# A graph kernel's second node maps: the next pair's transposes placed ahead of the current pair's products

**Trace summary.** How to read it: one execution, slowest core, us unless ns; L and a number is a source line. 1 busy time by engine, 2 the same in 40 slices (tenths; PEclk the granted TensorE clock), 3 DMA queues, 4 the chain that set the end, 5 groups by cost and what they waited for, 6 DMA issues and landing times. The chain is left out here.

```text
span 11326.0 us, 204311 instructions
## 1 busy us (share of the span) xinstructions
PE 9443.0 (83%) x46445; PEld 6944.5 (61%) x46445; DVE 8688.5 (77%) x27690; ACT 4335.3 (38%) x15456; POOL 8154.9 (72%) x7158
## 2 busy tenths in 40 slices
PE   8677888788888788787878888888879999999977
PEld 4377777777777777777766566565654444444435
DVE  0866666666666666666679999999958999999966
ACT  3000000000000000000027777777725777777742
POOL 0188888888888888888867777777735777777743
PEclk9966666666666666666669999999968999999989
DMA  6455655555555555555541111111126878887894
GB/s 183 122 113 113 113 113 112 113 112 112 112 111 113 112 111 112 112 112 111 112 86 27 26 27 27 26 27 27 26 81 182 216 216 216 216 216 216 216 135 133
DMA packets 944904, 1321.81 MB, mean 117 GB/s; under 512 B 275637, under 2 KB 762879, under 8 KB 944741
## 3 DMA queue, kind: packets, MB, share of 16 engines
q0 software_dynamic: 535008, 964.86, 42.9%
q1 hardware_dynamic: 389827, 341.33, 9.5%
q10 hardware_dynamic: 20034, 15.22, 0.5%
HBM read 849.67 MB, written 471.16 MB: 117 GB/s over the span
## 5 line engine op out<-in xcount | busy, mean ns | idle before, releaser
L1065 PE MATMUL weight<-shared 128*128 128x64 f32 (+2 forms) x16640 | 3606.9, 391 | 1058.8 <-issue 798.2
L1065 PEld LDWEIGHTS weight<-shared 128*128 128x128 f32 x16640 | 3319.7, 288 | 1296.1 <-issue 1147.1
L504 POOL DMA_INDIRECT acc<-shared,sidx x1664 | 2690.6, 1617 | 520.5 <-issue 485.7
L1313 ACT ACTIVATE shared<-weight 128x160 f32<-128x160 f32 x1664 | 504.3, 303 | 5025.1 <-PE weight L1065 5018.5
L552 POOL DMA_INDIRECT rectab<-shared x1666 | 1872.5, 1124 | 545.3 <-issue 507.6
L579 POOL DMA_INDIRECT arena<-ftab,zz x1856 | 1760.9, 949 | 687.0 <-issue 534.7
L494 POOL DMA_INDIRECT arena<-prodtab,gidx x1664 | 1646.0, 989 | 681.4 <-issue 426.9
L798 DVE SCALAR_TENSOR_TENSOR shared<-arena,shc 128x160 f32<-128x160 f32 x1664 | 642.2, 386 | 1605.1 <-DMA arena<-prodtab,gidx 1605.1
L1469 ACT ACTIVATE arena<-arena,zz 128x96 f32<-128x96 f32 x5568 | 1638.7, 363 | 483.8 <-DMA arena<-ftab,zz 474.6
L1065 PE MATMUL bank<-arena,zs 128*128 128x449 f32 x3712 | 1606.5, 555 | 17.6 <-DVE arena L980 17.6
L1065 PE MATMUL bank<-zzT,WU 128*64 128x125 f32 x8000 | 1110.4, 282 | 433.7 <-ACT zzT L1313 376.2
(11 more groups left out here) (194 smaller groups left out, 13027.7 us busy)
## 6 DMA issues: line engine op xcount, KB each, us to landing
acctab<-zs SPq DMA_DIRECT2D x928, 224.5 KB
arena<-ftab,zz POOLq DMA_INDIRECT x1856
rectab<-shared POOLq DMA_INDIRECT x1666
arena<-prodtab,gidx POOLq DMA_INDIRECT x1664, 3.5
acc<-shared,sidx POOLq DMA_INDIRECT x1664, 3.5
prodtab<-nout POOLq DMA_DIRECT2D x50, 531.2 KB, 7.4
rectab<-zeros SPq DMA_DIRECT2D x116, 176.0 KB
zz<-rectab SPq DMA_DIRECT2D x464, 44.0 KB
```

What stands on the lines that cost most here:

```text
L504: pool.indirect_dma_start(acc[j % n], bass.IndirectOffsetOnAxis(ap=sidx[:, j:j + 1].bitcast(u32), axis=0), sums[:, j, 0:width], None, comp ...
L1065: return nc.tensor.matmul(o, a, c, start=start, stop=stop)
L1313: return nc.scalar.activation(o, a, ACT.Copy)
```

**Starting point.**

| what | value |
| --- | --- |
| median of 3 runs (lowest to highest) | 11376.61 us (11363.29 to 11378.42) |
| the profiled execution | 11327.63 us, span 11326.0 us |
| busy over the whole span | TensorE 83%, VectorE 77%, GpSimd 72%, ScalarE 38% |
| the node maps' stretch, first to last copy of L945 | 8302.6 to 8567.3 us |
| 8400 to 8450 us, busy of 50 us | TensorE 39.56, VectorE 21.12, ScalarE 5.81, GpSimd 9.54 |
| granted TensorE clock from 8300 to 8550 us | 0.50 of full speed |
| share of the DMA engines, 8400 to 8450 us | 0.39 |

**Computes.**

```python
x0 = x[:, :64]
x1 = x[:, 64:].reshape(n, 32, 3)
a = node_attr
sc = jnp.concatenate([x0 @ Wsc0 * a * inv8,
                      (jnp.einsum('num,uv->nvm', x1, Wsc1) * a[..., None] * inv32).reshape(n, 96)], axis=1)
f0 = x0 @ Wl1_0 * a * inv8
f1 = jnp.einsum('num,uv->nvm', x1, Wl1_1) * a[..., None] * inv32
e0 = f0[edge_src]
e1 = f1[edge_src]
...
x = _layernorm(x + _L1_gnn_ref(x, ...))
```

**Patch.** In the second layer's node maps, TensorE's order is altered: the transposes of pair n+1 are issued before the products of pair n, with the helper `pipelined` in place of `looped`. The instructions are the same ones, and the other engines' programs are unchanged.

```diff
-            def layer1_maps(h):
-                for s in range(2):
-                    n = 2 * h + s
-                    transpose_d(n, h, s)
-                    pe.wait_ge(d_Ts, n + 1)
-                    wait(pe, d_out, n - 1)
-                    for b in range(2):
...
-            looped(pe, NU // 2, layer1_maps)
+            def products_d(n, h, s, following):
+                following()
+                pe.wait_ge(d_Ts, n + 1)
+                wait(pe, d_out, n - 1)
+                for b in range(2):
+                    o = bank[2 + 2 * s + b][0:NP, :]
+                    mm(o[:, 0:2 * S0], pT[0:S0, s, NP * b:NP * (b + 1)], WN0[:, :, :].rearrange("p a n -> p (a n)"))
+                    mm(o[:, 2 * S0:2 * D], pT[:, s, NP * (2 + b):NP * (3 + b)], WN1f).then_inc(d_mm, 1)
+
+            pipelined(pe, NU, transpose_d, products_d)
```

More of the change, by code:

```diff
@@ L1219, in transpose_d @@
                 transpose_pair(xin[:, 2 * s:2 * s + 2, :], bank[s]).then_inc(d_T, 1)
-            def layer1_maps(h):
-                for s in range(2):
-                    n = 2 * h + s
-                    transpose_d(n, h, s)
-                    pe.wait_ge(d_Ts, n + 1)
-                    wait(pe, d_out, n - 1)
-                    for b in range(2):
-                        o = bank[2 + 2 * s + b][0:NP, :]
-                        mm(o[:, 0:2 * S0], pT[0:S0, s, NP * b:NP * (b + 1)], WN0[:, :, :].rearrange("p a n -> p (a n)"))
-                        mm(o[:, 2 * S0:2 * D], pT[:, s, NP * (2 + b):NP * (3 + b)], WN1f).then_inc(d_mm, 1)
-            looped(pe, NU // 2, layer1_maps)
+            def products_d(n, h, s, following):
[7 more added lines that the diff above has]
+            pipelined(pe, NU, transpose_d, products_d)
             def edge_scalars(i, k, of):
```

**Estimate beforehand.** The prediction took a serial chain per pair as the bound: 4.5 + 0.8 + 4.5 = 9.8 us against 5.37, over 48 pairs 211 us, allowed as 205. It forecast 11,582 us, range 11,540 to 11,620.

**Outcome.** Run time went up by 1.8%.

The changed kernel takes 11576.53 us (median of 6 runs, 11563.72 to 11590.99) against 11376.17 us (6 runs) of the kernel before: 200 us more, ratio 1.0179 with a 95% interval of 1.0166 to 1.0192, which is 189 to 218 us. It is slower.

The account below looks back on a forecast made before the run.

Parts of the forecast that it names:

- one chain per pair: In the 50-pair node-map loop, load, transposes, products and VectorE's work run one after another: 9.8 us a pair against 5.37.
- VectorE's end to the transposes: First link in the loop: VectorE ends a pair at 8400.97, the next load has landed at 8405.49, 4.5 us.
- Transposes to products: Second link in the loop: transposes on TensorE until the next matmul can start, 0.8 us.
- Products to VectorE's end: Third link in the loop: products from 8401.45 to VectorE's end at 8405.97, 4.5 us.
- Forty-eight such steps: In the loop, about 4.4 us more for each of 48 pairs, as the first two loads go out together: 211 us.
- a small allowance: In the loop, stores run beside the load before and after, so 205 us is allowed in place of 211.
- the next stage would cover nothing: After the loop, the next stage's gathers and TensorE wait for the whole loop, so it can cover none of the loss.
- The way to the other side: Load lands early enough for the transposes; loop falls to TensorE's 4.2 us, kernel to 11,320 us; chance of faster 0.01.

**Why the prediction was right.**

The main cause of the 200 us: the new order put the products of a pair, which were ready, behind the transposes of the next pair, and the load that those transposes need cannot be issued before VectorE has finished the pair before, as there are only two input buffers. Per pair TensorE waited 5.5 us for the load (253.9 us over 46 pairs), where it had waited 0.24 us on average. With four input buffers and the same new order the kernel took 0.9945 of the kernel before (11271.63 us, on a chip where the kernel before took 11330.58), instead of 1.0179.

- That load, transposes, products and VectorE's work would form one chain per pair was forecast, and is what the trace shows: one step of the loop went from 5.37 to 9.81 us.
- The chain's links were taken from one round of the trace before. VectorE's end to the transposes was put at 4.5 us and took 4.25 in one round of the trace after, 4.35 on average over the 48 waits of the stretch (4.02 to 4.75). Transposes to products were put at 0.8 us and took 0.94. Products to VectorE's end were put at 4.5 us and took 4.53. So the first link was put 0.15 us too high on average and the second 0.14 us too low; they cancel by luck, so that the forecast sum of 9.8 us meets the 9.81 us of the average step.
- Forty-eight such steps were to cost 211 us, less a small allowance, which made it 205. The stretch grew by 211.2 us, so the allowance shows nowhere in it: the stores ran beside the load before and after, and the time from the issue of the 1 KB load to the transposes was nearly the same (3.78 us on average over the 23 waits before, 3.71 over the 48 waits after). The median grew by 200 us (11582 us forecast, 11576.53 measured). Whether the difference of 11 us between stretch and median is more than the runs' scatter cannot be told: the interval of the ratio spans 189 to 218 us. That the allowance brought the forecast nearer to the median is therefore luck too.
- That the next stage would cover nothing held: what follows the stretch took 2757.4 us, and 2758.7 before.
- The way to the other side was a load that lands early: a loop at TensorE's own 4.2 us a pair and a kernel at 11,320 us, 56 us below the kernel before. With two buffers that did not happen; with four, which make the load early, a pair took 4.13 us and the median lay 59 us below that of the kernel before on the same chip. Of the 61.5 us saved in the stretch, 18 are there with four buffers and the old order (ratio of that kernel 0.9991, interval 0.9982 to 1.0001), and 43.6 come with the new order on top.
- That it is the place behind the load, and not the interleaving as such, that costs, shows in a third run: with two buffers and the transposes moved between the products of the two tiles, so that half of the products are ahead of the load, the kernel took 1.0110 of the kernel before (11454.27 us against 11330.58).

The Trainium skill, in "PSUM — Partial Sum Buffer", section "Engine vs sequencer instructions", states that TensorE's matmuls "start and complete in program order". The trace agrees: the products' operand was in place at 8401.02 us, and they started at 8409.91 us, behind the transposes that waited for the load. The Trainium skill, in "Trainium Kernel Development and Optimization", section "Best Practices", recommends double buffering so that transfers overlap with compute. Here two buffers gave that overlap in the old order, when the load of one pair ran under the products of the other (0.24 us of wait a pair on average, 11.2 us over 47 pairs), and gave none in the new one.

The transposes wait for both loads of a pair, though they read only the features, 156 KB, which are issued 0.44 us ahead of the 1 KB of node scalars. What the 3.6 us from the issue of the second load (8405.35) to the start of the transposes (8408.97) are made of was not tried, nor whether the first load lands earlier.

**What to carry to other kernels.**

Before work of the next step is moved ahead of work of the current one on an engine that runs in order, look up which event frees the buffer that the moved work reads. If the overtaken work is what the engine was doing while that buffer was freed and filled again, the move takes this cover away: the freeing, the load and the overtaken work become one chain, and the move needs more buffers first. Here the new order cost 1.8% with two buffers and gained 0.55% with four; three were not tried. To price it, add up the links of the new chain from the timeline of before and set the sum beside the present step; a short wait that shows before (0.24 us a pair on average here) says that the transfer lands just in time, not that it is short: it took 3.8 us from its issue on average.

**What the runs showed of the hardware that was not expected.**

With the new order and four input buffers TensorE was recorded as busy without a gap, and was still granted half its clock. The clock had fallen at the loop's start, from 1.00 (8308 to 8312 us) to 0.50 (8316 to 8320 us), while TensorE stood idle for the first load, and it did not rise in the 200 us of work that followed. That wait, and windows of the run (span, then busy us of TensorE, its weight loads, VectorE, ScalarE and GpSimd, the granted clock, DMA share, GB/s):

```profile
8320.37 0.39 PE L1069 MATMUL weight<-ident,xin 125*64 125x125 f32 x1 [9.62 <-DMA nv<-in_node_vec_dram]
```

```profile
8350.00:8400.00 50.00, 50.00 (x147) 32.77 (x146) 27.29 (x125) 7.62 (x24) 12.83 (x25) 0.50 0.52 149
8400.00:8450.00 50.00, 50.00 (x146) 32.94 (x147) 27.11 (x122) 7.62 (x24) 12.73 (x24) 0.50 0.52 149
8450.00:8500.00 50.00, 50.00 (x148) 32.83 (x146) 26.93 (x121) 7.62 (x24) 12.72 (x24) 0.50 0.52 150
```

A granted clock of 0.50 is the lower of TensorE's two levels, 1.2 GHz. The durations bear the record out. In the kernel before, a transpose of this shape (125x96 weights, 125x125) took 270 ns at the median in the stage ahead, where the granted clock was 0.96 to 0.97 (mean of stretches from 5870 to 8300 us), and 415 ns in this loop:

```profile
L1158 PE MATMUL bank<-ident,xc x100: 270/270/415, 5869.8 to 8261.1; 125*96 125x125 f32 x100
...
L1061 PE MATMUL weight<-ident,xin x100: 415/415/415, 8298.6 to 8562.1; 125*96 125x125 f32 x100
```

The record does not always agree with the durations: in the first 330 us of the kernel before it says 1.00, and the transposes of this shape took 415 ns there too (17.5 to 311.8 us). Why the clock stays down in a stretch with no gap was not tried.
